# A spiking recurrence cut into four pieces, value bias, count and residual reordered, and another order of work in the second normalisation

## The chip, the cores and the metric

The kernel runs on one core of a Trainium2 chip. The metric is the device time of one execution in microseconds (us), and the time of a kernel is the median of its runs. The engines are TensorE (PE; its weight loads are shown apart as PEld), VectorE (DVE), ScalarE (ACT), GpSimd (POOL) and SyncE (SP). Each works through its own list of instructions in order; they wait for one another on semaphores.

## The reference

The input `x` has 16 samples, 32 channels and 16 x 16 pixels, in float32. A group norm and a depthwise convolution come first, and their result is added to `x`. The pixels then become 256 tokens of 32 channels. A sparse attention with a spike gate follows, on layer-normed tokens, and its result is added. The second layer norm feeds up to 33 steps of feed-forward and attention whose weights are chosen from 19 operations by an argmax over the first token; here three feed-forward and two attention steps are carried out. Cut to what the change touches:

```python
# spike gate: sequential over the 256 tokens, one current per sample and token
cur = x @ Ws + bs
def step(mem, c):
    mem = decay * mem + c              # decay = exp(-0.1)
    spk = mem >= THRESHOLD             # 1.0
    mem = where(spk, 0.0, mem)
    return mem, spk
spike_ind = spikes.mean over the samples; gate = spike_ind != 0     # one flag for each token
mask = ((j <= i) & (j >= i - 32) | (j % 16 == 0) | (j < 4)) & gate[j]
V = x @ Wv + bv
out = softmax(where(mask, Q K^T * scale, -inf)) @ V @ Wo + bo
t = t + out
# second normalisation, over the 32 channels of a token
m, s = mean(t), var(t);  h = (t - m) / sqrt(s + 1e-5)
```

## The kernel before, in words

The 512 rows of sample and channel are worked on as four groups (g) of 128 rows: four samples with 32 channels each. Tokens are 256 columns, or two halves (h) of 128 rows where tokens are on the partitions.

Ahead of the change: Toeplitz filters are built from the convolution's weights, multiplied with `x`, turned to tokens and normalised by VectorE (`layernorm`). TensorE turns the two normed halves back (L714), and ScalarE and VectorE copy one half each to `xt`. TensorE then works on a list of tasks whose results go to two PSUM banks in turn; a task may be filled when the one two places before it was drained. `PRE` lists who drains each task, A for ScalarE and D for VectorE. The tasks in order are the current of the spikes (`K_CUR`, L719), four groups each of queries and keys (L536, drained at L1024 and L1028), four groups of values (L704, drained at L1032), the spike count (`K_CNT`, L748) and the residual's two halves (`K_RES`, L542, drained with the output bias at L950).

The spike gate is VectorE's. It takes the decay of each token as given (0 behind a spike), runs the whole recurrence as one scan over 256 tokens on 16 partitions, compares the potential with the threshold to get new decays, and repeats. A block of `LIF_ITERS` = 10 such sweeps is followed by a test whether the last sweep changed any decay; further blocks run only if it did:

```python
for i in range(LIF_ITERS):                                                       # sweeps(), L1272
    link(nc.vector.tensor_tensor_scan(mem[:, :], dec[i % 2][:, 0:S], cur[:, :], 0.0, ALU.mult, ALU.add))
    link(nc.vector.tensor_scalar(dec[1 - i % 2][:, 1:S + 1], mem[:, :], 1.0, DECAY, ALU.is_lt, ALU.mult))
```

`link` makes VectorE wait for the instruction's own end. After the test a register is loaded with its answer (L1287) and a branch taken; the spikes are written (L1297), TensorE sums them over the samples (L748), VectorE makes the flags (`spm`, L1299) and adds them to the static mask (`negm`, L1302). GpSimd adds the value bias to `v` in eight additions once ScalarE has copied a group (L482); TensorE's first weighing waits for all eight (L579).

In the masked attention VectorE adds mask and scores and takes the row maximum (`row_max`, L1318), GpSimd shifts by it (L456), TensorE turns the shifted scores (L571), ScalarE takes the exponentials (L957), TensorE weighs the values (L585) and sums (L591), in four rounds of four samples; scores of a round are made two turns into the round before (L553). VectorE divides by the sums (`masked_output`, L1325 and L1326) and, for the last two groups, adds the residual (L1333); GpSimd adds it for the first two.

The second normalisation goes by groups: TensorE centres over the channels (`centred`, L768), ScalarE squares (L1043), TensorE gathers the variances (`variance`, L773), ScalarE takes the root (L1052), VectorE inverts (L1346), GpSimd spreads the inverse over a sparse tile (L354; VectorE for the last group), TensorE broadcasts it (`scale`, L782), VectorE multiplies (`normed`, L1353). In the midst VectorE chooses the first operation (`argmax_op`, L1212), which releases the loads of its weights and a wait of ScalarE between the first and second square. The choice stood ahead of VectorE's third output; the third centring stood behind the first two variances. `spare` issues matmuls whose result nobody reads (L620).

## Time and profile before

| | |
|---|---|
| median of 3 runs (lowest to highest) | 186.04 us (185.8 to 187.44) |
| profiled execution, its own time | 187.47 us |
| its span, first to last instruction | 185.4 us |
| busy, share of the span: PE, DVE, ACT, POOL | 84%, 62%, 41%, 34% |
| mean granted TensorE clock | 0.917 |
| chain that ended last, by engine | PE 54%, DVE 25%, issue 7%, POOL 6%, ACT 3% |

"Idle before" is the rest of the engine ahead of a group, with the instruction that ended most of it; the chain of waits follows the work that ended last back from the last instruction.

### The profile page before, as it was taken

The page shows a single profiled execution, that of the slowest core. Times are in us where ns is not written, and L with a number is a line of the kernel's source. Part 1 is how long each engine was busy: PE and PEld are TensorE (multiplying, and loading weights), DVE is VectorE, ACT ScalarE, POOL GpSimd, SP SyncE. Part 2 cuts the span into 40 slices and gives each one's busy share as a digit, 9 for nine tenths or more (in the row PEclk, how much of TensorE's full clock was granted, in tenths as well). Part 3 has the DMA queues.
Part 4 walks back from the last instruction along what each step waited for, and adds up shares of the span by engine and source line. Part 5 has one row for each costly group of instructions (what it writes and reads, how often), then busy time and mean ns, then how long its engine had stood idle before and what let it go on. Part 6 is the DMA issues. An engine that isn't in the chain of part 4 may idle for free.

```text
span 185.4 us, 4438 instructions
## 1 busy us (share of the span) xinstructions
PE 155.7 (84%) x1449; PEld 96.4 (52%) x1457; DVE 114.5 (62%) x358; ACT 76.3 (41%) x151; POOL 62.7 (34%) x157
## 2 busy tenths in 40 slices
PE   7999997769806999999799999799987897998870
PEld 5779754234604665565444267455642574565420
DVE  1462667938986369829633536688764366787661
ACT  3473511417702254245333524423565144335650
POOL 2770000010641677640400007677300076773000
PEclk9999999999965589999755599999999999999999
DMA  4900000000000000001000100000001000000003
GB/s 145 338 28 0 0 4 3 0 0 4 4 0 0 2 4 0 0 0 30 0 4 0 29 0 4 0 0 5 0 4 29 0 0 0 0 0 0 0 0 117
DMA packets 3019, 3.48 MB, mean 19 GB/s; under 512 B 505, under 2 KB 2361, under 8 KB 3002
## 3 DMA queue, kind: packets, MB, share of 16 engines
q1 hardware_dynamic: 2858, 3.00, 5.3%
q10 hardware_dynamic: 144, 0.25, 0.4%
q8 instruction: 10, 0.16, 0.4%
q14 instruction: 7, 0.06, 0.1%
HBM read 2.73 MB, written 0.53 MB: 18 GB/s over the span
## 4 chain that ended last, share of the span: by engine, by line
PE 54%; DVE 25%; issue 7%; POOL 6%; ACT 3%; DVEq 2%; POOLq 0%; ACTq 0%
PE bank L571 9%; PE bank L553 7%; POOL shifted L456 6%; PE bank L640 6%; PE bank L585 5%; PE bank L591 4%; DVE mem L1274 4%; DVE sinv L1325 4%; PE bank L838 4%; PE bank L658 3%; PE bank L845 3%; DVE shifted L1318 3%; PE bank L782 2%; PE bank L625 2%; ACT big L957 2%
## 5 line engine op out<-in xcount | busy, mean ns | idle before, releaser
L456 POOL TENSOR_SCALAR shifted<-shifted,nmax 128x256 f32<-128x256 f32 x96 | 44.3, 484 | 39.7 <-DVE nmax L1318 39.7
L957 ACT ACTIVATE big<-bank 128x512 f32<-128x512 f32 x48 | 26.6, 595 | 38.5 <-PE bank L571 38.4
L571 PE MATMUL bank<-ident,shifted 128*128 128x128 f32 x192 | 28.7, 292 | 5.5 <-POOL shifted L456 3.8
L1318 DVE CUSTOM_DVE_ANT_0 shifted<-bank,zeros 128x256 f32<-128x256 f32 x64 | 22.7, 420 | 13.5 <-PE bank L553 13.5
L571 PEld LDWEIGHTS bank<-ident,shifted 128*128 128x128 f32 x192 | 21.8, 147 | 14.9 <-POOL shifted L456 9.7
L1325 DVE RECIPROCAL sinv<-bank 128x256 f32<-128x256 f32 x12 | 21.0, 1752 | 3.9 <-PE bank L591 3.9
L1318 DVE CUSTOM_DVE_ANT_0 shifted<-bank,negm 128x256 f32<-128x256 f32 x32 | 11.3, 421 | 5.8 <-PE bank L553 5.6
L585 PE MATMUL bank<-big,v 128*32 128x256 f32 x192 | 12.9, 385 | 0.0
L591 PE MATMUL bank<-big,onesc 128*32 128x256 f32 x192 | 12.7, 381 | 0.0
L1095 ACT ACTIVATE big<-bank,wfs 128x512 f32<-128x512 f32 x16 | 9.9, 686 | 6.6 <-PE bank L838 6.6
L977 ACT ACTIVATE big<-bank 128x512 f32<-128x512 f32 x14 | 8.2, 599 | 7.8 <-PE bank L640 7.8
L620 PE MATMUL bank<-constf,ident 128*128 128x512 bf16 x34 | 10.2, 412 | 1.4 <-issue 0.7
L640 PE MATMUL bank<-ident,filt 128*128 128x128 f32 x96 | 11.2, 274 | 0.0
L640 PEld LDWEIGHTS bank<-ident,filt 128*128 128x128 f32 x96 | 10.6, 142 | 1.0 <-issue 0.7
L1161 DVE COPY big<-bank 128x512 f32<-128x512 f32 x10 | 6.8, 686 | 6.4 <-PE bank L640 6.3
L845 PE MATMUL bank<-big,wfs 128*32 128x256 f32 x96 | 7.9, 468 | 3.0 <-DVE big L1447 1.5
L838 PE MATMUL bank<-hT,wfs 32*128 32x512 f32 x48 | 9.7, 803 | 0.6 <-DVE hT L1326 0.6
L553 PE MATMUL bank<-hT,qT 32*128 32x256 f32 x128 | 9.2, 400 | 0.1
L477 POOL TENSOR_TENSOR bdv<-wvo,constf 128x128 f32<-128x128 f32 x1 | 0.5, 477 | 24.3 <-issue 24.3
L363 POOL TENSOR_TENSOR filt<-kx,wx 128x16 f32<-128x16 f32 (+3 forms) x27 | 7.1, 311 | 4.1 <-DMA wx<-wx_dram 4.1
L482 POOL TENSOR_TENSOR v<-v,bvo 128x128 f32<-128x128 f32 x8 | 4.9, 644 | 10.5 <-ACT v L1032 10.5
L620 PEld LDWEIGHTS bank<-constf,ident 128*128 128x128 bf16 x41 | 3.6, 103 | 8.7 <-issue 4.8
(170 smaller groups left out, 227.9 us busy)
## 6 DMA issues: line engine op xcount, KB each, us to landing
xrev<-xrev_dram SPq DMA_DIRECT2D x1, 512.0 KB, 4.9
xin<-xtok_dram SPq DMA_DIRECT2D x1, 512.0 KB, 5.5
out_dram<-outT SPq DMA_DIRECT2D x2, 256.0 KB, 2.8
maskc<-maskc_dram SPq DMA_DIRECT2D x1, 256.0 KB, 5.3
kx<-kx_dram ACTq DMA_DIRECT2D x1, 248.0 KB, 3.0
wf<-wf_dram SPq DMA_DIRECT2D x3, 81.0 KB, 1.9
wx<-wx_dram SPq DMA_DIRECT2D x1, 216.0 KB, 3.9
constf<-constf_dram SPq DMA_DIRECT2D x1, 186.0 KB, 4.9
```

The lines of the kernel that those rows point to most:

```text
L456: last = nc.gpsimd.tensor_scalar(sh[b % NSH][:, ih, :], sh[b % NSH][:, ih, :], -1.0, nmax[:, b, ih:ih + 1], ALU.mult, ALU.add)
L553: mm = pe.matmul(bank[b % 4][:, h * S:(h + 1) * S], qT[rows, g, h * P:(h + 1) * P], keys[rows, g, :], start=True, stop=True, tile_position ...
L571: mm = pe.transpose(bank[4 + b % 2][:, jh * S + ih * P:jh * S + (ih + 1) * P], sh[b % NSH][:, ih, jh * P:(jh + 1) * P], ident)
L585: pe.matmul(out[q * C:(q + 1) * C, 0:S], v[:, jh, b, :], probT[b][:, jh, :], start=(jh == 0), stop=(jh == NH - 1), tile_position=(0, q * C))
L591: mm = pe.matmul(out[q * C:(q + 1) * C, S:2 * S], onesc[:, :], probT[g * GB + q][:, jh, :], start=t is not st and jh == 0, stop=(jh == NH ...
L620: pe.matmul(into, ident[:, 0:P // 2].bitcast(BF16), constf[:, 0:2 * P].bitcast(BF16), start=True, stop=True)
L640: mm = pe.transpose(bank[TBANK[n]][:, u * P:(u + 1) * P], flat(filt[:, ck, a0:a0 + YH, :]), ident)
L838: pe.matmul(bank[HBANK[gp][q]][:, :], w1r[rows, :], flat(hT[rows, 2 * gp:2 * gp + 2, :]), start=True, stop=True, tile_position=(q * C, 0)) ...
L845: mm = pe.matmul(bank[ZBANK[n]][q * C:(q + 1) * C, 0:S], w2s, relu[:, q, n, :], start=True, stop=True, tile_position=(0, q * C))
L957: nc.scalar.activation(flat(probT[b]), bank[4 + b % 2][:, :], ACT.Exp).then_inc(s_P, 1)
L1318: m = nc.vector.tensor_tensor_reduce(sh[b % NSH][:, ih, :], scores[:, ih * S:(ih + 1) * S], negm[:, ih, :] if masked else zeros[:, :], -1. ...
L1325: link(nc.vector.reciprocal(sinv[:, g, :], bank[YBANKS[g % 2]][:, S:2 * S]))
```

## The change

The spike recurrence is first run on four overlapping pieces of the tokens (64 tokens with 32 ahead of them for warming up, all four side by side on 128 partitions): nine scans and eight comparisons on 96 columns. The pieces' decays are put together, and one whole sweep follows. The spikes go to TensorE at once; the test of whether that sweep changed a decay comes behind them, and the register load and branch come behind the mask. If it did change one, blocks of ten whole sweeps run as before, and spikes, count and mask are made again. TensorE makes the second count in any case and waits for VectorE to pass the branch.

The current's product writes four strips of 32 rows. ScalarE copies it in three pieces, and later puts the whole current together in four more copies, behind the keys.

The value bias is split on GpSimd into three bfloat16 parts and added by TensorE in the product of the values. The scores of the first four samples are issued after the second group of values, the residual's transposes after the fourth, all of it ahead of the count. Fillers stand before and behind the count.

In the second normalisation VectorE makes its third output ahead of the choice of the operation; TensorE makes the third centring ahead of the first variance, the fourth variance ahead of the scales, waits for VectorE's copies of the first two groups, and puts fillers between.

```diff
+LIF_CHUNK = S // GB
+LIF_WARM = 32
+LIF_LEN = LIF_WARM + LIF_CHUNK
+LIF_FIRST = 9
...
-        PRE = "A" + "A" + "AD" + "A" + "AAAA" + "AAAA" + "AAAA" + "D" + "AA"
+        PRE = "A" + "A" + "AD" + "A" + "AAAA" + "AAAA" + "AAAA" + "AA" + "D"
...
@@ GpSimd, ahead of and behind the value weights
+            nc.gpsimd.memset(flat(wsb[:, :, :]), 0.0).then_inc(s_wsz, 1)
+            nc.gpsimd.memset(curk[:, :], 0.0).then_inc(s_wsz, 1)
+            nc.gpsimd.memset(deck[0][:, :], DECAY)
+            nc.gpsimd.memset(deck[1][:, :], DECAY).then_inc(s_deck, 1)
+            nc.gpsimd.memset(thirds[:, :], 0.5 / C).then_inc(s_bvs, 1)
...
-            for g in range(NG):
-                wait(pool, s_da, 0, count("A", STATIC[:K_V + g + 1]))
-                for h in range(NH):
-                    vg = v[:, h, g * GB:(g + 1) * GB, :]
-                    nc.gpsimd.tensor_tensor(vg, vg, rep(bvo[:, :], GB), ALU.add).then_inc(s_vb, 1)
+            nc.gpsimd.tensor_copy(bvs[:, :], bvo[:, :]).then_inc(s_bvs, 1)
...
@@ weigh_pe
-            if t is st and g == 0:
-                pe.wait_ge(s_vb, NG * NH)
@@ TensorE
             for g in range(NG):
-                mm = pe.matmul(st.bank(K_CUR)[0:B, 0:S], wsb[:, g, :], xt[:, g, :], start=(g == 0), stop=(g == NG - 1))
+                for q in range(GB):
+                    a = max(q * LIF_CHUNK - LIF_WARM, 0)
+                    z = (q + 1) * LIF_CHUNK
+                    mm = pe.matmul(st.bank(K_CUR)[q * C:(q + 1) * C, LIF_LEN - z + a:LIF_LEN], wsb[:, g, :], xt[:, g, a:z],
+                                   start=(g == 0), stop=(g == NG - 1), tile_position=(0, q * C))
...
+            pe.wait_ge(s_bvs, 7)
             for g in range(NG):
-                values(st, K_V + g, xt, g, bdv[:, :])
-            st.drained(pe, K_V)
+                k = K_V + g
+                st.fill_wait(pe, k)
+                for h in range(NH):
+                    out = st.bank(k)[:, h * P:(h + 1) * P]
+                    pe.matmul(out, thirds[:, :], rep(bvs[:, :], GB), start=True, stop=False)
+                    mm = pe.matmul(out, xt[:, g, h * P:(h + 1) * P], bdv[:, :], start=False, stop=True)
+                mm.then_inc(s_task, 1)
+                if g == 1:
+                    scores_pe(pe, (0, 1, 2, 3), kt)
+            for h in range(NH):
+                transposed_pe(pe, K_RES + h, tok, h)
...
             def before_spikes():
-                scores_pe(pe, (0, 1, 2, 3), kt)
+                spare(bank[5], 3)
                 pe.wait_ge(s_spk, 1)
                 st.fill_wait(pe, K_CNT)
                 pe.matmul(st.bank(K_CNT)[:, 0:S], onesb[:, :], spk[:, :], start=True, stop=True).then_inc(s_task, 1)
-                for h in range(NH):
-                    transposed_pe(pe, K_RES + h, tok, h)
-                spare(bank[5], 2)
+                spare(bank[5], 9)
+                pe.wait_ge(s_spk, 2)
+                pe.matmul(COUNTB[:, 0:S], onesb[:, :], spk[:, :], start=True, stop=True).then_inc(s_count, 1)
...
+            centred(2)
             variance(0)
             variance(1)
...
-            centred(2)
             variance(2)
+            pe.wait_ge(s_hc, 1)
+            spare(bank[1], 2)
             centred(3)
+            spare(bank[1], 1)
+            variance(3)
             scale(0)
+            spare(bank[1], 1)
             scale(1)
-            variance(3)
+            spare(bank[1], 1)
             scale(2)
-            spare(bank[1], 4)
             scale(3)
@@ ScalarE
-            nc.scalar.activation(cur[:, :], st.bank(K_CUR)[0:B, 0:S], ACT.Identity, bias=bsr[0:B, :]).then_inc(s_da, 1)
+            act.wait_ge(s_wsz, 2)
+            nc.scalar.activation(curk[0:C, LIF_WARM:], st.bank(K_CUR)[0:C, LIF_WARM:LIF_LEN], ACT.Identity, bias=bsr[0:C, :])
+            nc.scalar.activation(curk[C:2 * C, :], st.bank(K_CUR)[C:2 * C, 0:LIF_LEN], ACT.Identity, bias=bsr[C:2 * C, :])
+            nc.scalar.activation(curk[2 * C:, :], st.bank(K_CUR)[2 * C:, 0:LIF_LEN], ACT.Identity, bias=bsr[2 * C:, :]).then_inc(s_da, 1)
...
+            for q in range(GB):
+                nc.scalar.activation(cur[:, q * LIF_CHUNK:(q + 1) * LIF_CHUNK], curk[q * C:q * C + B, LIF_WARM:],
+                                     ACT.Copy).then_inc(s_curA, 1)
@@ VectorE
+            link(nc.vector.tensor_scalar(deck[0][:, 1:], curk[:, :], 1.0, DECAY, ALU.is_lt, ALU.mult))
+            for i in range(LIF_FIRST):
+                link(nc.vector.tensor_tensor_scan(memk[:, :], deck[i % 2][:, 0:LIF_LEN], curk[:, :], 0.0, ALU.mult, ALU.add))
+                if i + 1 < LIF_FIRST:
+                    link(nc.vector.tensor_scalar(deck[1 - i % 2][:, 1:], memk[:, :], 1.0, DECAY, ALU.is_lt, ALU.mult))
+            for q in range(GB):
+                done = nc.vector.tensor_scalar(dec[0][:, 1 + q * LIF_CHUNK:1 + (q + 1) * LIF_CHUNK],
+                                               memk[q * C:q * C + B, LIF_WARM:], 1.0, DECAY, ALU.is_lt, ALU.mult)
+            link(done)
+            dve.wait_ge(s_curA, GB)
+            sweep(0)
+            nc.vector.tensor_scalar(spk[:, :], mem[:, :], 1.0, None, ALU.is_ge).then_inc(s_spk, 1)
+            spikes_of(0)
+            settled()
+            st.filled(dve, K_CNT)
+            spiked(st.bank(K_CNT))
+            dve.wait_ge(s_mask, 16)
+            wait(dve, s_dd, 0, count("D", STATIC[:K_CNT + 1]))
+            nc.vector.tensor_tensor(negm[:, :, :], maskc[:, :, :], rep(spm[:, :], NH), ALU.add).then_inc(s_negm, 1)
             reg_u, reg_c = dve.alloc_register("dve_unsettled"), dve.alloc_register("dve_chain")
...
+            nc.vector.memset(dmax[:, :], 0.0).then_inc(s_spk, 1)
             dve.wait_ge(s_negm, 1)
...
             attention_dve(0, True, masked_output)
+            masked_output(2)
...
             argmax_op(row[:, 0:NOPS])
-            masked_output(2)
             for g in range(2):
                 dve.wait_ge(s_rq, g + 1)
-                nc.vector.tensor_copy(hT[:, g, :], bank[CENTREB[g]][:, 0:S])
+                nc.vector.tensor_copy(hT[:, g, :], bank[CENTREB[g]][:, 0:S]).then_inc(s_hc, 1)
```

`sweep`, `spikes_of` and `settled` are the scan, the comparison and the five instructions of the test as they stood in `sweeps`; `spiked` is L1299.

## Rows read from the trace of the kernel before

**Rows 1.** The page's first line.

```profile
span 185.4 us, 4438 instructions
```

**Rows 2.** Instructions on tile `mem`: durations ns min/median/max, first and last start.

```profile
L1274 DVE TENSOR_TENSOR_SCAN mem<-dec,cur x10: 678/678/822, 42.7 to 52.7; 16x256 f32<-16x256 f32 x10
L1276 DVE TENSOR_SCALAR dec<-mem x10: 282/284/368, 43.4 to 53.6; 16x256 f32<-16x256 f32 x10
```

**Rows 3.** Chain of waits, 54 to 72 us: start, length, what.

```profile
55.48 0.55 DVEq L1287
...
56.47 0.29 DVE spk L1297
...
56.81 0.41 PE bank L748
...
57.77 0.70 DVE negm L1302
...
58.64 0.42 DVE shifted L1318
...
59.52 0.95 POOL shifted L456 x2
...
65.45 1.86 POOL shifted L456 x4
...
69.99 2.32 POOL shifted L456 x5
```

**Rows 4.** Windows: stretch, length, busy us (instructions) by engine, PEclk, DMA share, GB/s.

```profile
50.42:52.62 2.20, 0.00 (x0) 0.00 (x0) 2.10 (x4) 0.84 (x2) 2.20 (x5) 1.00 0.00 0
58.64:66.27 7.63, 6.86 (x36) 4.56 (x35) 4.53 (x25) 2.81 (x5) 4.50 (x10) 0.50 0.00 1
88.00:90.16 2.16, 0.89 (x17) 0.78 (x18) 2.09 (x5) 1.13 (x5) 0.00 (x0) 1.00 0.00 0
90.16:98.04 7.88, 7.51 (x30) 3.94 (x30) 2.45 (x8) 2.42 (x5) 2.48 (x5) 0.50 0.01 2
```

**Rows 5.** Chain of waits, 80 to 108 us.

```profile
80.77 1.00 PE bank L591 x16
...
84.01 1.75 DVE sinv L1325
...
89.96 1.06 PE bank L768 x2
...
91.07 2.07 PE bank L782 x4
...
95.61 1.49 PE bank L620 x3
...
98.25 2.13 PE bank L838 x6
...
103.15 3.64 PE bank L845 x32
```

**Rows 6.** Groups by line, 24 to 42 us: count, busy us, mean ns, idle before.

```profile
L1208 DVE TENSOR_TENSOR_SCAN tabf<-codem 19x33 f32<-19x33 f32 x1 | 0.2, 214 | 0.0
...
L1207 DVE TENSOR_SCALAR codem<-code 19x33 f32<-19x33 f32 x1 | 0.2, 170 | 0.0
```

**Rows 7.** Timeline, 36 to 52 and 82 to 108 us: start, length, what, idle before.

```profile
35.75 1.03 PE L620 MATMUL bank<-constf,ident 128*128 128x512 bf16 x4
...
37.35 0.66 PE L542 MATMUL bank<-ident,xh 128*128 128x128 f32 x4 [0.58 <-DVE xh L1243]
...
39.88 1.89 PE L719 MATMUL bank<-xt,wsb 128*16 128x256 f32 x8 [0.99 <-DVE xt L1260]
...
46.91 2.43 PE L704 MATMUL bank<-bdv,xt 128*128 128x128 f32 x16
...
49.27 1.15 PE L553 MATMUL bank<-kt,qT 32*128 32x256 f32 x16
...
86.03 1.18 PE L773 MATMUL bank<-sqT,gather 128*32 128x32 f32 x32
```

More of the change, by code:

```diff
@@ L180, in build @@
         bdv = sb("bdv", [P, NG * C])
+        bvs, bvr = sb("bvs", [P, C], BF16), sb("bvr", [P, C])
+        thirds = sb("thirds", [P, P], BF16)
         bda = sb("bda", [P, NG * C])
-        wsb = sb("wsb", [P, NG, B])
+        wsb = sb("wsb", [P, NG, C])
         wvo = sb("wvo", [P, P])
         bvo = sb("bvo", [P, C])
+        curk = sb("curk", [P, LIF_LEN])
+        memk = sb("memk", [P, LIF_LEN])
+        deck = [sb(f"deck{i}", [P, LIF_LEN + 1]) for i in range(2)]
         cur = sb("cur", [B, S])
@@ L293, in build @@
         K_V = K_Q + 2 * NG
[L294 to L296 removed]
+        K_RES = K_V + NG
+        K_CNT = K_RES + NH
+        K_ATT = K_CNT + 1
         STATIC = CONVT + PRE + RESY
@@ L477, in _ @@
             nc.gpsimd.tensor_tensor(bdv[:, :], wvo[:, :], blk, ALU.mult).then_inc(s_bdv, 1)
-            for g in range(NG):
-                wait(pool, s_da, 0, count("A", STATIC[:K_V + g + 1]))
-                for h in range(NH):
-                    vg = v[:, h, g * GB:(g + 1) * GB, :]
-                    nc.gpsimd.tensor_tensor(vg, vg, rep(bvo[:, :], GB), ALU.add).then_inc(s_vb, 1)
+            nc.gpsimd.tensor_copy(bvs[:, :], bvo[:, :]).then_inc(s_bvs, 1)
+            pool.wait_ge(s_bvs, 3)
+            last = bvo
+            for i in (1, 2):
+                rows = slice((i + 1) * C, P)
+                nc.gpsimd.tensor_tensor(bvr[rows, :], last[rows, :], bvs[rows, :], ALU.subtract).then_inc(s_bvs, 1)
+                pool.wait_ge(s_bvs, 2 + 2 * i)
+                nc.gpsimd.tensor_copy(bvs[rows, :], bvr[rows, :]).then_inc(s_bvs, 1)
+                pool.wait_ge(s_bvs, 3 + 2 * i)
+                last = bvr
             def residual(g):
@@ L945, in attention_act @@
         def attention_act(act, base, masked, meanwhile=()):
-            if masked:
-                for h in range(NH):
-                    st.filled(act, K_RES + h)
-                    nc.scalar.activation(outT[:, :, h * P:(h + 1) * P], st.bank(K_RES + h)[:, :].rearrange("p (g s) -> p g s", g=NG),
-                                         ACT.Identity, bias=bor).then_inc(s_da, 1)
             for m in meanwhile:
@@ L1036, in _ @@
                 copy_values(st, K_V + g, g)
+            for h in range(NH):
+                st.filled(act, K_RES + h)
+                nc.scalar.activation(outT[:, :, h * P:(h + 1) * P], st.bank(K_RES + h)[:, :].rearrange("p (g s) -> p g s", g=NG),
+                                     ACT.Identity, bias=bor).then_inc(s_da, 1)
             nc.scalar.activation(table[:, :], eps[0:1, :], ACT.Exp)
@@ L1270, in _, with settled @@
             dve.wait_ge(s_zero, 4)
-            def sweeps():
-                for i in range(LIF_ITERS):
-                    link(nc.vector.tensor_tensor_scan(mem[:, :], dec[i % 2][:, 0:S], cur[:, :], 0.0, ALU.mult, ALU.add))
-                    link(nc.vector.tensor_scalar(dec[1 - i % 2][:, 1:S + 1], mem[:, :], 1.0, DECAY, ALU.is_lt, ALU.mult))
+            def settled():
                 link(nc.vector.tensor_tensor(diff[:, :], dec[0][:, 0:S], dec[1][:, 0:S], ALU.not_equal))
@@ L1292, in _ @@
                         chain["base"], chain["n"] = dve.snap(reg_c), 0
-                        sweeps()
+                        for i in range(LIF_ITERS):
+                            sweep(i + 1)
+                            spikes_of(i + 1)
+                        settled()
                         dve.reg_alu(reg_c, reg_c, chain["n"], ALU.add)
                         dve.reg_load(reg_u, unsettled[0:1, 0:1])
-            chain["base"], chain["n"] = dve.snap(reg_c), 0
-            nc.vector.tensor_scalar(spk[:, :], mem[:, :], 1.0, None, ALU.is_ge).then_inc(s_spk, 1)
-            st.filled(dve, K_CNT)
-            nc.vector.tensor_scalar(spm[:, :], st.bank(K_CNT)[:, 0:S], 0.5, NEG, ALU.is_lt, ALU.mult).then_inc(s_dd, 1)
-            dve.wait_ge(s_mask, 16)
-            wait(dve, s_dd, 0, count("D", STATIC[:K_CNT + 1]))
-            nc.vector.tensor_tensor(negm[:, :, :], maskc[:, :, :], rep(spm[:, :], NH), ALU.add).then_inc(s_negm, 1)
+                nc.vector.tensor_scalar(spk[:, :], mem[:, :], 1.0, None, ALU.is_ge).then_inc(s_spk, 1)
+                dve.wait_ge(s_count, 1)
+                nc.vector.tensor_scalar(spm[:, :], COUNTB[:, 0:S], 0.5, NEG, ALU.is_lt, ALU.mult).then_inc(s_spm, 1)
+                dve.wait_ge(s_spm, 1)
+                dve.wait_ge(s_negm, 1)
+                nc.vector.tensor_tensor(negm[:, :, :], maskc[:, :, :], rep(spm[:, :], NH), ALU.add).then_inc(s_negm, 1)
+                dve.wait_ge(s_negm, 2)
+            chain["base"], chain["n"] = dve.snap(reg_c), 0
+            nc.vector.memset(dmax[:, :], 0.0).then_inc(s_spk, 1)
             dve.wait_ge(s_negm, 1)
```

29 lines of the change are left out of this document (21 added, 8 removed).

## The prediction, made before the changed kernel ran

> **What bounds the kernel now.** I read the page first, for the span [rows 1]; then the chain of waits, for what has to follow what; then durations by tile and by line; then the timeline, for what lies beside the chain; then windows cut where the granted clock changes.
>
> The chain between the first normalisation and the first attention is VectorE alone. Ten scans and ten comparisons of the spiking recurrence run one behind the other from 42.7 to 53.6 [rows 2]. The settling test, a register load and a branch follow, and only then the spikes go to TensorE to be counted; count, mask and masked scores stand in series to the first score reduction at 58.64 and GpSimd's first shift at 59.52 [rows 3]. TensorE meanwhile has nothing to do: it rests from 50.42, the clock falls from 2.4 to 1.2 GHz after 2.20 us without a matmul, and all of the first round of the masked attention, up to 66.27, runs at 1.2 GHz [rows 4]. So the recurrence is paid for twice, in its own length and in what the slow clock does behind it.
>
> The second normalisation is such a place too. TensorE has gaps in it from 88 on; at 90.16 the clock falls to 1.2 GHz for the rest of it [rows 4], and the chain there is almost wholly TensorE [rows 5].
>
> **The recurrence in four pieces.** Removed: nine whole sweeps. Added: nine scans and eight comparisons on 96 columns, one starting comparison, four comparisons of 64 columns that put the pieces together, then one whole sweep. A scan takes 678 ns on 256 columns [rows 2] and 214 on 33 [rows 6], so 2.08 ns a column, and 345 on 96; a comparison 282 and 170, so 202 on 96 and 186 on 64. With 0.03 us from one linked instruction to the next (43.4 less 42.7 less 0.68, rounded up), the pieces cost 0.23 + 9 x 0.375 + 8 x 0.23 = 5.4 us, the four comparisons, of which only the last is waited for, 0.55, the whole scan 0.71, the spikes 0.28 [rows 2, 3]: 7.0 us, where it was 14.4 (from 42.4, one comparison ahead of the first scan, to 56.75). The slow sweeps (up to 822 ns) are gone too, as GpSimd no longer adds the value bias while they run; that is inside these numbers.
>
> The start moves as well. The current's product is 8 TensorE records in 1.89 us; it becomes 32, of at most 96 columns in four strips of the array. The nearest row is 32 narrow records in 1.18 us [rows 7], 37 ns each; I take 1.2. Bounds: 0.7 if the four strips overlap wholly, 1.9 if nothing is won. ScalarE then makes three copies instead of one, 0.3 us more, so VectorE starts 0.4 us earlier, at 42.0, and the spikes are ready at 49.0. The Trainium skill speaks against this step: "TensorE: Matmul & The Clock Gate", section "Wait — 56ns, not 53.3ns?", gives about 62 ns to issue a small matmul where instructions are decoded in software. By that, 32 records cost 1.98 us, an estimate, and the step would win nothing and start everything 0.8 us later; the row of 37 ns contradicts it here.
>
> **What is late next: TensorE's queue.** The count stands in the queue behind work that stood elsewhere before. Queries and keys move by the same 0.4 us, so the values start at 46.5 instead of 46.9 [rows 7]. Values: 2.43 us, plus eight bias products with one-pass weights. Each costs about a quarter of a 0.26 us filler plus a weight load; I take 0.1 each, 0.8 in all (bounds 0.4 and 1.6). Then the scores of the first four samples, 1.15; the residual's transposes, 2 x 0.66; three fillers, 0.75; count 0.25 [rows 7]. 46.5 + 3.2 + 1.15 + 1.3 + 0.75 = 52.9. So the spikes wait 3.9 us for TensorE, and the settling test (1.6 us of VectorE's, now behind the spikes) is hidden under that wait. The bias adds that leave GpSimd weren't on the path: their values are wanted by the weighing in the second round, after 65.45 [rows 3]. GpSimd's new clearing of tiles lies in its idle time ahead of the value weights, its five small steps on the bias in the time of the queries and keys.
>
> From the count to the mask's last step the distance stays, 0.96 us; to 53.86. Behind it now stand the register load (0.55 us) and branch that stood ahead of the spikes, 1.11 together with their gaps [rows 3]. They start when the mask's step is issued, as the load is the sequencer's, so reductions start at about 55.05 instead of 58.64: **3.6 us won**. Bounds: 2.9 if load and branch run after the mask's step, 4.4 if TensorE's queue is 0.8 us shorter. The second count and its nine fillers (9 x 0.25 from 53.2) are over by 55.5, before the first shifted scores reach TensorE at 56.9; nothing waits for them.
>
> With the fillers, TensorE's longest gap is 1.3 us, not six. If the clock stays at 2.4 GHz, the first round takes what the second takes: GpSimd starts its rounds at 59.52, 65.45 and 69.99 [rows 3], so 5.93 us becomes 4.54: **1.4 us won**; none if the clock falls anyway.
>
> **Second normalisation.** VectorE's output of the third group starts at 81.8 in the old clock time, when its sums are there, instead of 84.01 behind the choice of the operation [rows 5]. Little of these 2.2 us arrives: the choice now follows this output and precedes the copies and the fourth output, and ScalarE waits for the choice before its second square, its table load and the third square. The reordering alone gives **0.4 us** (0 to 0.6).
>
> The rest hangs on the clock. The third centring no longer leaves a gap, two fillers cover the wait for the last residual, and one stands between each two scales. At 1.2 GHz, from 89.96: centring 1.06, two scales 2.07, variance, scale, three fillers 1.49, scale; hidden products follow at 98.25 [rows 5]. At 2.4 GHz I halve each: centring 0.5, fillers 1.0, variance 0.5, four scales 2.1; 0.8 more is waiting, mostly for VectorE's last inversion, which follows its second group's normalising: from 89.6 that is 94.5, not 98.25, **3.7 us won** with the reordering. Behind it the feed-forward step runs at 1.2 GHz today; its products, 2.13 and 3.64 [rows 5], would save 2.9 us at most. I take **1.2 us** (0 to 2.9): VectorE's share of the hidden layer comes between them, and as the scales use 32 rows of the array only, the clock may yet fall there.
>
> **Sum.** 3.6 + 1.4 + 3.7 + 1.2 = 9.9 us off the profiled execution's 187.47 (span 185.4 and 2.07 around it). That one lies 1.43 above the median of 186.04; taken off the median: **176.1 us**. All steps after are untouched and only move.
>
> **The rivals.**
> *The clock falls in the second normalisation again.* For it: the variance products are as narrow as before and scales use a quarter of the rows; with TensorE busy nearly throughout after 90.16 the clock didn't rise [rows 4]. Against: the gaps are filled. Then 3.6 + 1.4 + 0.6 = 5.6: 180.4 us. Chance 0.27.
> *TensorE's queue or the clock eats the pieces' gain.* If the first round stays at 1.2 GHz, values, scores and transposes come later than reckoned (1.6 instead of 0.8 for the bias), and the normalisation's clock falls too, about 2.3 remain: 183.7. Chance 0.12.
> *The pieces don't settle, and it is slower.* The tenth sweep is compared with the pieces' ninth; one differing entry sends VectorE through ten more whole sweeps (10.3 us), a test and branch (2.6), count, mask and its sum (1.9): reductions at about 69.5, 10.9 later than now; with TensorE at rest, 0.6 at most comes back: 196 us. The old chain shows one block of ten sweeps to be enough for this input. Carrying the reference's recurrence out on its input, whole sweeps change 462, 184, 58, 19, 9, 4, 6, 5, 1 and 0 entries; in four pieces with 32 tokens of lead, nine sweeps and a whole one, the last changes none, and no potential is nearer than 0.001 to the threshold. Chance 0.05.
> *The change doesn't do what it says*, as the recurrence was covered: the chain excludes that [rows 2, 3]; the cover that exists is TensorE's queue, reckoned above.
>
> The forecast has 0.53; 0.03 is for none of these. The range is **173.5 to 181.8**: down to the terms at their best (4.4 + 1.4 + 3.9 + 2.9 = 12.6), up to the first rival with the first round slow as well. Within 1%, 1.9 us either way, a measurement of this kernel can't tell a change from none. Faster by more than that holds the forecast, the first rival and half of the second: 0.86; same 0.08, slower 0.06 with the third.
>
> **What would show it.** Nine scans near 0.35 us and one of 0.68; no second block. The count's matmul directly behind transposes and fillers, about 4 us behind the spikes; if it follows them at once, my queue is wrong. First reduction near 55. The granted clock at 1.0 through the first round: GpSimd's first two rounds 4.5 apart. In the second normalisation the clock at 1.0 up to the hidden products, the last scale some 4 us after the fourth residual; if it is 0.5 there, the first rival holds. The prediction is wrong if the whole sweeps come back, or if the time is over 181.8.

## The result

The changed kernel takes 178.96 us (median of 10 runs, 178.08 to 183.09), the kernel before 186.74 (10 runs, 184.57 to 190.35): a ratio of 0.966, interval 0.961 to 0.971, or 6.4 us less. Here and below, ratios and intervals are taken over each kernel's faster executions and medians over all of them, so the two need not agree. Forecast were 9.9 us less, 176.1, in a range of 173.5 to 181.8. Direction and range held; the gain is two thirds of the forecast.

The profiled execution of the changed kernel has a span 6.8 us shorter. These are the page's first line and its granted clock in 40 slices:

```profile
span 178.6 us, 4541 instructions
...
PEclk9999999997999699999995799999999999999999
```

The long stretches at 1.2 GHz are gone; three short ones are left ahead of the end. This execution took 180.39 us at a mean granted clock of 0.962, and eleven of the kernel's thirteen other runs had a higher one (0.967 to 0.989), so the three stretches are not there in every execution. The windows, with the columns of [rows 4], give their places:

```profile
41.99:45.41 3.42, 3.42 (x9) 1.99 (x9) 3.05 (x11) 1.66 (x4) 0.00 (x0) 0.50 0.00 0
...
59.06:62.47 3.41, 3.41 (x24) 2.38 (x20) 1.77 (x11) 1.05 (x2) 1.84 (x5) 0.50 0.00 0
...
93.19:100.02 6.83, 6.49 (x46) 2.58 (x46) 3.62 (x10) 3.96 (x7) 0.09 (x1) 0.50 0.08 22
```

The first lies in the queries and keys, the second in the first round of the masked attention, the third in the feed-forward step. The second normalisation itself ran at 2.4 GHz.

The pieces of the recurrence, by the tile that holds their potentials (columns as in [rows 2]):

```profile
L1341 DVE TENSOR_TENSOR_SCAN memk<-deck,curk x9: 357/357/357, 42.0 to 47.1; 128x96 f32<-128x96 f32 x9
L1343 DVE TENSOR_SCALAR deck<-memk x8: 211/211/211, 42.4 to 46.9; 128x96 f32<-128x96 f32 x8
L1345 DVE TENSOR_SCALAR dec<-memk x4: 184/184/188, 47.5 to 48.1; 16x64 f32<-16x64 f32 x4
```

Nine scans and no second block: the recurrence settled. The scans no longer differ among themselves, as they did in [rows 2] while GpSimd added the bias. Three rows of the timeline show the start, the spikes and the count:

```profile
39.76 0.87 PE L748 MATMUL bank<-xt,wsb 128*32 128x64 f32 x32 [0.98 <-DVE xt L1310]
...
49.54 0.28 DVE L1350 TENSOR_SCALAR spk<-mem 16x256 bf16<-16x256 f32 x1
...
53.16 0.28 PE L788 MATMUL bank<-spk,onesb 16*128 16x256 bf16 x1
```

The spikes are ready at 49.82 and the count starts at 53.16. The chain of waits of the same execution, to be held against [rows 3] and [rows 5]:

```profile
54.19 0.54 DVEq L1360
...
55.34 0.42 DVE shifted L1396
...
56.31 1.86 POOL shifted L471 x4
...
61.57 1.86 POOL shifted L471 x4
...
66.10 3.69 POOL shifted L471 x8
...
85.76 0.71 PE bank L808 x2
86.49 0.39 ACT sqT L1092
...
89.23 0.42 DVE hT L1431
89.65 0.26 DVE invg L1424
...
89.94 0.42 DVE invs L369
...
90.40 0.69 PE bank L822 x2
91.10 0.85 issue
...
92.18 1.08 PE bank L882 x6
...
96.24 3.68 PE bank L889 x32
```

Place by place against before: the first reduction 58.64 to 55.34, **3.30 us**; GpSimd's third round 69.99 to 66.10, 3.89, so **0.59** more; the fourth centring 89.96 to 85.76, 4.20, **0.31** more; the hidden products 98.25 to 92.18, 6.07, **1.87** more; the last feed-forward product's end 106.79 to 99.92, 6.87, **0.80** more. Behind that nothing more is won.

Two executions must not be compared by times from the span's start alone. TensorE's product for the current of the spikes, the first step that the change touches, starts at 39.88 before and at 39.76 here, but anywhere from 39.53 to 40.86 in the profiles below, and the shift is there already in the first normalisation, ahead of the change. Where the text below says "behind the product", it counts from that start.

### The profile page after: what moved, and what is told of

It reads as the page before. It is cut to its first block, busy times and chain, and to the rows that moved or that the text cites. A ratio compares the mean times of both kernels' runs of the same rounds, so it can differ in the third digit from the quotient of the medians.

```text
span 178.6 us, 4541 instructions
## 1 busy us (share of the span) xinstructions
PE 152.7 (86%) x1493; PEld 94.8 (53%) x1501; DVE 110.6 (62%) x362; ACT 77.4 (43%) x157; POOL 60.1 (34%) x160
## 4 chain that ended last, share of the span: by engine, by line
PE 56%; DVE 20%; issue 8%; POOL 7%; ACT 5%; DVEq 2%; ACTq 0%; POOLq 0%
PE bank L599 8%; PE bank L581 7%; POOL shifted L471 7%; PE bank L666 6%; PE bank L611 5%; PE bank L617 5%; DVE sinv L1403 4%; PE bank L564 4%; PE bank L882 3%; PE bank L684 3%; PE bank L889 3%; DVE shifted L1396 3%; PE bank L651 2%; ACT big L995 2%; PE bank L763 1%
## 5 line engine op out<-in xcount | busy, mean ns | idle before, releaser
L599 PE MATMUL bank<-ident,shifted 128*128 128x128 f32 x192 | 28.0, 286 | 6.8 <-POOL shifted L471 5.1
L599 PEld LDWEIGHTS bank<-ident,shifted 128*128 128x128 f32 x192 | 21.2, 144 | 15.5 <-POOL shifted L471 11.0
L646 PE MATMUL bank<-constf,ident 128*128 128x512 bf16 x45 | 12.3, 382 | 1.1 <-DVE xc L1284 0.6
L646 PEld LDWEIGHTS bank<-constf,ident 128*128 128x128 bf16 x52 | 4.3, 97 | 9.3 <-issue 4.2
L882 PE MATMUL bank<-hT,wfs 32*128 32x512 f32 x48 | 8.6, 721 | 0.6 <-DVE hT L1404 0.6
L1396 DVE DVE_READ_ACCUMULATOR2_ANT nmax<- 128x1 f32 x96 | 8.0, 83 | 0.0
```

The costliest lines, as they stand in the source:

```text
L599: mm = pe.transpose(bank[4 + b % 2][:, jh * S + ih * P:jh * S + (ih + 1) * P], sh[b % NSH][:, ih, jh * P:(jh + 1) * P], ident)
L646: pe.matmul(into, ident[:, 0:P // 2].bitcast(BF16), constf[:, 0:2 * P].bitcast(BF16), start=True, stop=True)
L882: pe.matmul(bank[HBANK[gp][q]][:, :], w1r[rows, :], flat(hT[rows, 2 * gp:2 * gp + 2, :]), start=True, stop=True, tile_position=(q * C, 0)) ...
L1396: m = nc.vector.tensor_tensor_reduce(sh[b % NSH][:, ih, :], scores[:, ih * S:(ih + 1) * S], negm[:, ih, :] if masked else zeros[:, :], -1. ...
```

## Experiments

All ratios are to the kernel before, measured beside it, with 95% intervals; the changed kernel's own is 0.966 (0.961 to 0.971).

### One part at a time

The first kernel is the changed one with the second normalisation's order and fillers put back (several lines of the code stand in one here):

```diff
-            masked_output(2)          # ahead of the choice of the operation
+            masked_output(2)          # behind it
-            centred(2); variance(0); variance(1); variance(2); ...; variance(3); scale(0); ...
+            variance(0); variance(1); centred(2); variance(2); centred(3); scale(0); scale(1); variance(3); scale(2); spare(bank[1], 4); scale(3)
```

> Only the recurrence in pieces with bias, count and residual reordered; the second normalisation as before. In the profiled pair the first reduction came 3.3 us earlier and the first round was 0.6 us shorter, the rest of the 6.8 us came later. If the two parts are independent: about 3.9 us less than before, 182.5, ratio 0.978 to 0.980. Rival, the parts hang together (the clock that the first part keeps up is what the second normalisation needs): the whole gain, 6.4 us, or at most 1 us less of it.

Measured: 183.76 us, ratio 0.972 (0.964 to 0.979). Three of its seven runs took 180.7 to 180.9 us at a mean granted clock of 0.96, four took 183.8 to 185.6 at 0.93. The profiled execution is one of the four: its clock falls at 86.38 and stays at 1.2 GHz for 17.07 us, and from the fourth centring to the hidden products it takes 8.29 us, as before.

The second is the kernel before with only these lines of the change:

```diff
+            centred(2)
             variance(0)
...
-            centred(2)
             variance(2)
+            pe.wait_ge(s_hc, 1)
+            spare(bank[1], 2)
             centred(3)
+            spare(bank[1], 1)
+            variance(3)
             scale(0)
+            spare(bank[1], 1)
             scale(1)
-            variance(3)
+            spare(bank[1], 1)
             scale(2)
-            spare(bank[1], 4)
             scale(3)
...
+            masked_output(2)
             dve.wait_ge(s_zeros, 1)
...
             argmax_op(row[:, 0:NOPS])
-            masked_output(2)
```

> Only the second normalisation's order with its fillers; recurrence, bias, count and residual as before. If the parts are independent: 2.5 to 3 us less than before, ratio 0.984 to 0.987, the clock at 1.0 until the hidden products. Rival, the order alone is worth 0.4 us and the clock falls as before: ratio 0.997 to 1.0.

Measured: 183.94 us, ratio 0.988 (0.983 to 0.994). In its profile the clock stayed up through the normalisation, to 94.42. But the first round of the masked attention, which this kernel does not touch, was short as well:

```profile
59.95 3.70 POOL L457 TENSOR_SCALAR shifted<-shifted,nmax 128x256 f32<-128x256 f32 x8 [6.52 <-DVE nmax L1323]
64.48 3.70 POOL L457 TENSOR_SCALAR shifted<-shifted,nmax 128x256 f32<-128x256 f32 x8 [0.84 <-DVE nmax L1323]
```

That is 4.53 us where the profile before shows 5.93 [rows 3]: the clock had fallen at 53.46 for 6.83 us only. So each part wins something by itself. Whether the two simply add up is open: 2.8% and 1.2% make 4.0%, which the intervals allow, but 2.8% rests on the three runs at the higher clock. The first kernel's interval also reaches the ratio of the whole change, as the rival would have it, and its four other runs are 3 us and more longer, the profiled one with the normalisation at 1.2 GHz. So how much the second part is worth may depend on whether the clock would have fallen there.

### Is TensorE's queue what the count waits for?

```diff
-LIF_FIRST = 9
+LIF_FIRST = 11
```

> The changed kernel with 11 sweeps on the pieces instead of 9: VectorE has 1.28 us more in front of the spikes (two scans and two comparisons of 0.64 each pair). If the count waits for TensorE's queue (spikes ready 3.3 us ahead of it): no change against the changed kernel, 0 to +0.2 us, first reduction near 55.3. Rival, VectorE's chain still sets the count: +1.3 us.

Measured: 178.61 us, ratio 0.958 (0.954 to 0.963): no slower. VectorE's timeline in this run:

```profile
50.27 0.28 DVE L1350 TENSOR_SCALAR spk<-mem 16x256 bf16<-16x256 f32 x1
...
53.55 0.42 DVE L1336 TENSOR_SCALAR spm<-bank 128x256 f32<-128x256 f32 x1 [1.29 <-PE bank L788]
...
55.34 0.42 DVE L1396 CUSTOM_DVE_ANT_0 shifted<-bank,negm 128x256 f32<-128x256 f32 x1
```

Four more instructions make the spikes 0.73 us later, less than the 1.28 put in, since in the changed kernel the last sweep waits 0.54 us for ScalarE to put the whole current together. The first reduction stands at 55.34, where it stood. The product starts at 39.71 here and at 39.76 there, so the comparison is fair. VectorE's recurrence has slack, 2.01 us of waiting for the count in the changed kernel's profile and 1.29 left in this one, and the queue theory holds.

The other side of that is to shorten the queue. The branch goes into the 2 us in which VectorE waits for the count; one count is then enough, since a recurrence that did not settle is finished before it:

```diff
             spikes_of(0)
             settled()
+            (register load, branch, further blocks if unsettled)
+            nc.vector.memset(dmax[:, :], 0.0).then_inc(s_spk, 1)
             st.filled(dve, K_CNT)
             spiked(st.bank(K_CNT))
...
-                pe.wait_ge(s_spk, 2)
-                pe.matmul(COUNTB[:, 0:S], onesb[:, :], spk[:, :], start=True, stop=True).then_inc(s_count, 1)
```

> The changed kernel with register load and branch ahead of the count, in the 2 us in which VectorE waits for it, and so with one count instead of two; the fallback for a recurrence that does not settle is kept. If the count waits for TensorE's queue: the count stays near 53.2, the first reduction comes 0.5 us earlier (54.85), 0.3 to 0.5 us off the time. Rival, the load and branch delay the count itself: no gain or up to 0.5 us more.

Measured: 178.86 us, ratio 0.964 (0.957 to 0.971). Rows of its timeline:

```profile
39.59 0.87 PE L748 MATMUL bank<-xt,wsb 128*32 128x64 f32 x32 [0.99 <-DVE xt L1308]
...
51.99 0.06 DVE L1367 MEMSET dmax<- 1x1 f32 x1 [1.13 <-issue]
52.11 0.28 PE L788 MATMUL bank<-spk,onesb 16*128 16x256 bf16 x1 [0.26 <-DVE dmax L1367]
...
53.82 0.42 DVE L1388 CUSTOM_DVE_ANT_0 shifted<-bank,negm 128x256 f32<-128x256 f32 x1 [0.18 <-DVE negm L1372]
```

The first reduction comes at 53.82, 1.5 us ahead of the changed kernel's profile; behind the product it is 14.23 us against 15.58. But almost all of that is the clock, which did not fall near 42 in this execution. Held against an execution without that fall whose program is the changed kernel's up to the second normalisation (the run without fillers there, below: 14.37), the early branch wins 0.14 us. Load and branch take 1.13 us and now end just ahead of the count, and the count waits for them: 12.52 us behind the product instead of 12.19. What the reductions no longer wait for, the count does; the rival is what happened. In the time the gain can't be told from none.

From there the two transposes of the residual are moved behind the count as well:

```diff
-            for h in range(NH):
-                transposed_pe(pe, K_RES + h, tok, h)
...
-                spare(bank[5], 3)
                 pe.wait_ge(s_spk, 1)
...
-                spare(bank[5], 9)
+                for h in range(NH):
+                    transposed_pe(pe, K_RES + h, tok, h)
+                spare(bank[5], 4)
```

> As the run before, and the residual's two transposes behind the count again, with four fillers behind them and none before. If the queue of TensorE is what the count waits for: the count comes 0.4 us earlier than with the branch alone (it then waits for the branch, near 52.75), first reduction near 54.45, 0.8 to 0.9 us less than the changed kernel. Rival, the residual's drain by ScalarE then delays something later, or the clock falls for want of work: no gain.

Measured: 180.07 us, ratio 0.971 (0.965 to 0.978). One of its six runs took 353.66 us, about twice the others, at a clock of 1.0; the ratio leaves it out, no trace of it was kept, and its cause is open. In the profile the first reduction is at 53.79, 14.26 behind the product, where the run before had 14.23: TensorE rests for 2.12 us until the branch lets it count. The queue is no longer what ends last once the branch stands ahead of the count, so moving the transposes too wins nothing.

Behind the product, in the profiles that bear on the queue (some belong to kernels further below):

| kernel | clock fell near 42 | count | first reduction |
|---|---|---|---|
| before | no | 16.93 | 18.76 |
| changed | yes | 13.40 | 15.58 |
| 11 sweeps | yes | 13.45 | 15.63 |
| no fillers in the normalisation | no | 12.19 | 14.37 |
| more fillers | no | 12.18 | 14.36 |
| branch first | no | 12.52 | 14.23 |
| branch first, residual behind | no | 12.56 | 14.26 |
| branch first, combined | no | 12.51 | 14.23 |
| no fillers around the count | no | 11.77 | 13.94 |

The largest step among the changed kernels is the fall near 42: it costs the count and the first reduction 1.2 us.

### What do the fillers carry?

```diff
-                spare(bank[5], 3)
...
-                spare(bank[5], 9)
```

> The changed kernel without the three fillers before the count and the nine behind it. If the fillers keep the clock up for the first round: the count comes 0.6 us earlier, but the first round runs at 1.2 GHz for its whole length and costs 0.7 to 1.4 us, in all 0 to +1 us against the changed kernel. Rival, the clock does not depend on them: 0.6 us less than the changed kernel.

Measured: 181.77 us, ratio 0.977 (0.971 to 0.983), about 2 us slower than the changed kernel. Rows of its timeline:

```profile
51.73 0.26 PE L787 MATMUL bank<-spk,onesb 16*128 16x256 bf16 x1 [0.21 <-ACT outT L1083]
...
54.87 3.68 POOL L471 TENSOR_SCALAR shifted<-shifted,nmax 128x256 f32<-128x256 f32 x8 [15.35 <-DVE nmax L1394]
...
60.66 3.68 POOL L471 TENSOR_SCALAR shifted<-shifted,nmax 128x256 f32<-128x256 f32 x8 [2.11 <-DVE nmax L1394]
```

Counted from the product the count comes 0.4 us earlier, not the expected 0.6, as it now waits for ScalarE's copy of the residual (L1083). The first round takes 5.79 us, nearly the 5.93 of [rows 3], where the executions with fillers and no fall take 4.53 to 4.55; the clock fell at 56.06. So VectorE's fourth division comes 0.8 us later behind the product than in the run without the normalisation's fillers. The rest of the 2 us lies in the feed-forward step, which this execution runs at 1.2 GHz from before its start:

```profile
90.19:100.43 10.24, 9.00 (x55) 3.61 (x56) 4.15 (x11) 4.21 (x8) 0.09 (x1) 0.50 0.06 13
```

From its first product to the end of its last it takes 8.8 us, 7.7 in the changed kernel. That the twelve fillers give back more than they cost in the queue is shown by the times; that this later fall is theirs too, one profile does not show.

In the second normalisation the same edit does something else:

```diff
             pe.wait_ge(s_hc, 1)
-            spare(bank[1], 2)
             centred(3)
-            spare(bank[1], 1)
             variance(3)
             scale(0)
-            spare(bank[1], 1)
             scale(1)
-            spare(bank[1], 1)
```

> The changed kernel without the five fillers of the second normalisation, its order kept. If the fillers hold the clock there: it falls near 86 to 90, the hidden products come 2 to 2.5 us later, and the time is 2 us above the changed kernel (ratio to before 0.974 to 0.980). Rival, the order alone holds it (third centring ahead of the variances, fourth variance ahead of the scales): within 0.5 us of the changed kernel.

Measured: 178.95 us, ratio 0.967 (0.962 to 0.973): the changed kernel's time. The window behind the centring, three rows of its chain, and four of its timeline:

```profile
88.01:94.84 6.83, 5.71 (x25) 2.44 (x24) 2.79 (x11) 1.86 (x5) 0.00 (x0) 0.50 0.00 1
```

```profile
84.70 0.68 PE bank L808 x2
...
88.80 1.21 PE bank L822 x2
...
90.69 1.75 PE bank L878 x3
```

```profile
40.55 0.87 PE L748 MATMUL bank<-xt,wsb 128*32 128x64 f32 x32 [0.98 <-DVE xt L1306]
...
54.92 0.42 DVE L1392 CUSTOM_DVE_ANT_0 shifted<-bank,negm 128x256 f32<-128x256 f32 x1
...
55.89 3.68 POOL L471 TENSOR_SCALAR shifted<-shifted,nmax 128x256 f32<-128x256 f32 x8 [15.77 <-DVE nmax L1392]
60.42 3.68 POOL L471 TENSOR_SCALAR shifted<-shifted,nmax 128x256 f32<-128x256 f32 x8 [0.85 <-DVE nmax L1392]
```

The clock falls without the fillers, but only at 88.01. From the fourth centring to the hidden products it is 5.99 us, against 6.42 with fillers and the clock up, 8.29 before. These five fillers buy nothing in the time: what the clock saves on the last scale (1.21 here, 0.69 with them) goes on the fillers between the scales. The expected 2 us more did not come.

Up to the second normalisation this program is the changed kernel's. Yet its clock falls neither near 42 nor in the first round, and that round takes 4.53 us with the same nine fillers and the same rest of TensorE behind them (1.61 us here, 1.60 there). So one program runs these stretches at either clock, in one execution or another.

### The clock held up everywhere

```diff
+            spare(SPAREB, 3)      # ahead of the current's product
+                    spare(SPAREB, 2)      # behind the first queries
+                spare(bank[5], 5)      # behind the second count
+            spare(bank[1], 3)      # behind the last scale
```

> The changed kernel with more fillers in TensorE's gaps: three before the current's product, two behind the first queries, five behind the second count, three behind the last scale. If gaps are what lets the clock fall: no fall at 42, none in the first round, so queries and keys 0.3 us and the first round 0.7 us shorter, and perhaps the feed-forward step at 2.4 GHz (up to 2 us): 1 to 2.5 us less than the changed kernel. Rival, these falls do not come from the gaps: no change, or 0.3 us more from the fillers themselves.

Measured: 178.50 us, ratio 0.963 (0.958 to 0.968). In the profiled execution the clock never falls. The clock in 40 slices, and the place that matters in its chain:

```profile
PEclk9999999999999999999999999999999999999999
```

```profile
95.34 3.42 DMA wa<-wa_dram
98.81 0.72 PE bank L862 x4
```

It is the test of the forecast's terms as they were meant. GpSimd's first two rounds start at 55.93 and 60.46, 4.53 apart (forecast 4.54). The first reduction is at 54.96, and 55.05 was forecast, but that agreement is luck: the product starts at 40.60, 0.72 us later than in the profile that the forecast was counted from, and behind the product the reduction comes at 14.36 instead of the forecast 15.17. Hidden products start at 91.10, 6.44 behind a fourth centring at 84.66, no sooner after it than in the changed kernel. The feed-forward step's own products end at 97.45, 6.35 behind its start, 1.4 us less than the 7.74 of the changed kernel at 1.2 GHz. But the gain does not reach the next step. The loads of that step's weights start with the choice of its operation and land at 98.76, after 3.42 us; TensorE's product of them (L862) waits 1.35 us for them. In the other profiles the same load took 1.6 to 2.2 us and nothing waited for it. In the time this kernel can't be told from the changed one.

### Order or clock in the second normalisation?

The changed recurrence with more fillers, and the old order of the normalisation with fillers where TensorE waited (two ahead of the third variance, four ahead of the fourth centring, none between the last two scales); shown against the order of the kernel before:

```diff
             centred(2)
+            pe.wait_ge(s_hc, 1)
+            spare(bank[1], 2)
             variance(2)
+            spare(bank[1], 4)
             centred(3)
...
-            spare(bank[1], 4)
             scale(3)
+            spare(bank[1], 3)
```

> The changed recurrence with the fillers of the run with more of them, and in the second normalisation the old order on VectorE and TensorE, with fillers put only where TensorE waits (two before the third variance, four before the fourth centring, none between the last two scales). Counted from the start of VectorE's fourth division to the first hidden product: 10.9 us before, 9.2 in the changed kernel. If the granted clock is what the new order bought: with the clock held at 1.0 the old order gives about 9.2 as well, and the time is that of the changed kernel, ratio 0.962 to 0.968. Rival, the order itself buys it: 10 us or more, and 1 to 2 us above the changed kernel.

Measured: 178.95 us, ratio 0.962 (0.954 to 0.970), the changed kernel's time. Window and chain:

```profile
88.62:98.86 10.24, 9.20 (x43) 3.33 (x43) 5.07 (x13) 4.47 (x9) 0.09 (x1) 0.50 0.01 2
```

```profile
76.05 1.00 PE bank L617 x16
...
79.29 1.75 DVE sinv L1406
...
82.61 1.68 DVE sinv L1406
...
92.45 2.13 PE bank L885 x6
```

From the fourth division to the hidden products: 9.84 us, between the 9.15 of the changed kernel and 10.9 before, although the clock fell again for the last two scales. So 1.1 of the 1.8 us that this stretch gained came in the old order too, with the clock up to 88.62; the other 0.7 is the order or that late fall, and this run does not part them. Ahead of the fourth division the new order shows: from the third group's sums to that division 5.6 us here, 5.1 in the changed kernel. In the whole time the two orders can't be told apart.

### The parts combined, and the inversion put first

The branch first, fillers ahead of the current's product, behind the first queries and behind the count (14), and none in the normalisation:

```diff
+            spare(SPAREB, 3)      # ahead of the current's product
...
+                    spare(SPAREB, 2)      # behind the first queries
...
-                spare(bank[5], 9)
+                spare(bank[5], 14)
...
-            spare(bank[1], 2)      # and the three single ones behind it
```

> The branch ahead of the one count, fillers before the current's product, behind the first queries and behind the count (14), and none in the second normalisation. If the three gains add (first reduction 1.1 us earlier than 54.9, no fall of the clock before the second normalisation, hidden products 0.4 us earlier without its fillers): 1 to 1.5 us less than the changed kernel, ratio 0.957 to 0.961. Rival, the next weights' load and the end take it back: ratio as the changed kernel, 0.966.

Measured: 179.05 us, ratio 0.962 (0.954 to 0.970): no clear gain over the changed kernel. The first reduction is at 54.99 in the profile, 14.23 behind the product as with the early branch alone, so 0.1 us of the expected 1.1 is there. The expectation took 1.1 from two executions that reached the product 1.0 us apart. The clock fell at 88.41 for 10.24 us here, over most of the feed-forward step. The second kernel of the pair takes up what the chain after the change shows ahead of the last scale, VectorE's inversion behind two outputs:

```diff
+            inverted(3)
             normed(0)
             normed(1)
-            inverted(3)
```

> As the combined kernel, and VectorE inverts the fourth group's deviation ahead of the first two normed outputs. If the last scale waits for VectorE's order: it comes 0.5 to 0.9 us earlier, the hidden products too, and the time is 0.4 to 0.9 us less than the combined kernel. Rival, the first two outputs are then late and the hidden products wait for them, or TensorE's branch of 0.85 us is what they wait for: no change.

Measured: 177.67 us, ratio 0.954 (0.946 to 0.963), 1.4 us below the kernel beside it, where 0.4 to 0.9 were expected; the two intervals overlap. Its chain:

```profile
84.71 0.69 PE bank L809 x2
...
86.55 2.10 PE bank L823 x8
88.65 0.72 issue
...
89.70 1.75 PE bank L879 x3
```

All four scales now stand in one piece; nothing of VectorE is between them. From the fourth centring to the hidden products it is 4.99 us, 1.0 less than in the run without fillers. So the last scale did wait for VectorE's order. This is the lowest time measured, but its interval and the changed kernel's just overlap, and the changed kernel with 11 sweeps is at 0.958.

## Why the prediction was right and wrong

**The pieces.** Forecast 7.0 us from start to spikes; it was 8.0. Of that 0.54 is the last sweep waiting for ScalarE, 0.2 the four comparisons that put the pieces together (0.78 instead of 0.55), and 0.3 the sweeps, at 0.64 us from one scan to the next instead of 0.61. The pieces themselves were sized well: 357 and 211 ns against 345 and 202. What was missed is the clock: it fell at 41.99 and slowed queries and keys, and with them ScalarE's copies and the values. In the run without the normalisation's fillers it did not fall, there is no such wait, and the recurrence takes 7.55.

**The current's product** took 0.87 us instead of 1.2, which came from a row of 32 narrower records and so was 0.3 too much. The prediction's sentence on the Trainium skill multiplied the page's 62 ns by 32 records.
**The queue** was named rightly, and the added sweeps showed it. Its length was too long in the sum: forecast 13.0 us behind the product, 12.2 where the clock did not fall. In the changed kernel's profile it is 13.40, as the fall near 42 put 1.2 us back. The bias products were too dear: two groups of values take 1.42 us (records from 47.40 to 48.82 in the timeline after), so about 0.1 us more a group than before, not 0.2.

**First reduction**: 3.6 forecast, 3.30 measured, of which 0.12 is an earlier product; behind the product 3.2, and 4.4 where the clock did not fall, the prediction's bound for a queue 0.8 us shorter.

**First round**: 1.4 forecast, 0.59 measured. The step that failed in this execution is that the fillers hold the clock through it: TensorE rested 1.60 us behind the second count, the gap that was put at 1.3, and the clock fell at 59.06. Where it did not fall the round took 4.53, so the size was right. Whether the cover was too short is not shown. Five more fillers in that gap went with a round of 4.53, but so did the same program without them, and so did the kernel before in all but its normalisation. The three profiles with a fall near 42 have one near 59 too; the profiles with fillers around the count and no fall near 42 have none.

**Second normalisation**: the reordering alone 0.4 forecast, 0.31 measured. The rest, 3.3, gave 1.87. Here the clock did hold, through the scales that the prediction feared for too, so the condition was met and the size was wrong: 6.42 us from the fourth centring to the hidden products, not 4.9. Halving the slow matmuls took for granted that they end last at 2.4 GHz. In the chain after they are only part of it. ScalarE's square, VectorE's output, inversion and placing stand in series between them, and TensorE's branch into the feed-forward step (0.85 us of "issue") comes to light, of which the chain before shows nothing. Putting the inversion first takes 1.0 us out of that.

**Feed-forward**: 1.2 forecast, 0.80 measured. The clock fell there, at 93.19, as the prediction feared. With it held the step's products took 6.35 us instead of 8.54 before, so 2.2 were to be had, but in that execution a load of the next weights, which was not in the sum, took 1.35 back.

**The rivals.** The clock in the normalisation: without fillers it fell there, but only for the last scale, and that cost nothing in the time. A fall as early as before was not seen in the new order; in the old order, behind the changed recurrence, it was, and the stretch took the 8.29 us of before. The queue, eating the gain: it did not, but the fall in the first round that it named happened, for half the round. Not settling: no profile shows a second block; of the run of 353.66 us there is no profile.

## What to carry to other kernels

A stretch at the slow clock is not worth half of its TensorE time: ask what ends last in it at the fast clock, and look for other engines' steps in series, branches and loads that lay beside the slow matmuls. Here fillers paid where TensorE had nothing else and its next work was bound by the clock (twelve around the count, about 2 us); between steps that wait for VectorE anyway they cost what they saved. When a chain is cut shorter, look for the queue it then waits in, and test it by adding work to the shortened part: if nothing moves, the queue is the bound. Before two profiles are compared, count both from a common instruction ahead of the change, and look whether the clock fell in one and not in the other: here either was worth more than most of the edits.

## What the runs showed that was not expected

The load of the next attention weights, 40 KB, landed after 1.6 to 2.2 us behind the first feed-forward step and after 3.42 in the run with the clock held up, so a step that ends early meets a wait of varying length. "DMA: Bandwidth & Descriptors" of the Trainium skill, section "Anatomy of one DMA — SWDGE (gpsimd) path", puts about 2 us of fixed cost on a transfer that GpSimd issues, most of it the confirmation of the write. This load is issued by SyncE, not by GpSimd; its shortest landings here, 1.6 to 1.7 us, lie a little below. What made that one load twice as long stays open.

In the changed kernel's profile the clock fell at 41.99, behind gaps of 0.98 us ahead of the current's product and of 0.53 behind the first queries. With three and two fillers in them it did not fall; but neither did it in four other profiles whose gaps there are the same (no fillers around the count, none in the normalisation, and the two kernels with the branch first). What decides between the two is not shown.
